# b2 of the expert layer added share by share on VectorE, and a swapped order of scores at the end of a group

### Which function is being tuned?

```python
x = x + attention(layernorm(x))     # 16 heads, softmax over 512 keys, its own residual inside
xf = layernorm(x)
probs = softmax(xf @ gate_w + gate_b)
gates, expert_idx = top_k(probs, 2)
h = relu(einsum('nc,ech->neh', xf, w1) + b1)          # E = 8, hidden 256
expert_out = einsum('neh,ehc->nec', h, w2) + b2
weights = einsum('nk,nke->ne', gates, one_hot(expert_idx, E))
x = x + einsum('ne,nec->nc', weights, expert_out)
```

### What was edited?

b2 no longer passes through TensorE. It is loaded spread over all partitions (512 KB written, behind group 7's maxima), and VectorE adds weight times b2 of one expert to the accumulator in 16 shares, each of four instructions on 128x128, at the places of two tables. The transposes of the weights, their copies on ScalarE, the b2 products and the two 128x512 additions are gone. The waits for VectorE's own additions after out0 and out1 are put only ahead of their use. Apart from that, in the second half of the first step of a group TensorE issues its pair of score tiles ahead of the transposed pair, instead of behind it.

```diff
-SMALL_AFTER_OUT = {2: "ctx1_1", 3: "attn1", 4: "out1", 5: "wT0", 6: "x2_1", 7: "b2_0", 10: "wT1", 12: "b2_1"}
+SMALL_AFTER_OUT = {2: "ctx1_1", 3: "attn1", 4: "out1", 6: "x2_1"}
+SHARES_BEFORE = {7: [(0, 3)]}
+SHARES_AFTER = {2: [(0, 0)], 3: [(0, 1), (0, 2)], 8: [(0, 4)], 9: [(0, 5), (0, 6)], 10: [(0, 7)], 11: [(1, 0), (1, 1)],
+                12: [(1, 2)], 13: [(1, 3), (1, 4)], 14: [(1, 5)], 15: [(1, 6)], 16: [(1, 7)]}
+SHARES_BY = [E * (b + 1) for b in range(B)]
...
+                if k == B2_BEHIND:
+                    sp.dma_start(b2_all[:, :, :].rearrange("p e c -> p (e c)"), d["b2"].broadcast_to([P, E * C])).then_inc(b2_in, 16)
...
                 sp.wait_ge(y_added, E * (b + 1) + (1 if tiles.start else 0))
+                sp.wait_ge(shares_added, SHARES_BY[b])
...
-                elif kind.startswith("wT"):
-                    fill(name)
-                    pe.wait_ge(weight_ready, b + 1)
-                    last = pe.transpose(small[0:QT * E, 0:P], weight[b][:, :, :].rearrange("p q e -> p (q e)"), ident[:, :])
-                elif kind == "b2":
-
-                    fill(name)
-                    pe.wait_ge(b_in, 16 * 2)
-                    last = pe.matmul(small, wT[b][:, :], b2[:, :], start=True, stop=True)
...
                 for side in range(2):
-                    if b_step:
+                    behind_max = side == 1 and t % QT == 0
+                    if b_step and not behind_max:
                         score_t(w, 2 * side)
                         score_t(w, 2 * side + 1)
...
                         score(t, 2 * side)
                         score(t, 2 * side + 1)
+                    if b_step and behind_max:
+                        score_t(w, 2 * side)
+                        score_t(w, 2 * side + 1)
...
-                if n == 6:
-                    copy_weights_turned(0)
...
-                if n == 11:
-                    copy_weights_turned(1)
...
-                dve.wait_ge(small_emptied, small_before(f"out{b}") + 1)
...
-            def add_b2(b, n):
-
-                dve.wait_ge(small_filled, small_before(f"b2_{b}") + 1)
-                dve.wait_ge(y_added, n + 1)
-                dve.tensor_tensor(acc[b][:, :, :], small_of(f"b2_{b}").rearrange("p (q c) -> p q c", q=QT), acc[b][:, :, :], ALU.add)\
-                   .then_inc(small_emptied, 1)
-                dve.wait_ge(small_emptied, small_before(f"b2_{b}") + 1)
+            def add_share(b, e, outputs):
+
+                dve.wait_ge(b2_in, 16)
+                dve.wait_ge(weight_ready, b + 1)
+                dve.wait_ge(y_added, outputs)
+                for q in range(QT):
+                    last = dve.scalar_tensor_tensor(out=acc[b][:, q, :], in0=b2_all[:, e, :], scalar=weight[b][:, q, e:e + 1],
+                                                    in1=acc[b][:, q, :], op0=ALU.mult, op1=ALU.add)
+                last.then_inc(shares_added, 1)
+                dve.wait_ge(shares_added, E * b + e + 1)
...
                 if n == 8:
-                    add_b2(0, n - Y_LAG - 1)
                     gate_weights(1)
-                if n == 13:
-                    add_b2(1, n - Y_LAG - 1)
+                for b, e in SHARES_BEFORE.get(n, ()):
+                    add_share(b, e, n - Y_LAG)
                 add_expert(n - Y_LAG)
...
+                for b, e in SHARES_AFTER.get(n, ()):
+                    add_share(b, e, n - Y_LAG + 1)
```

More of the change, by code:

```diff
@@ L83 @@
 PROBS_RING = 3
-W1_BEHIND, W2_BEHIND = (1, 2), (3, 4, 5, 6)
+W1_BEHIND, W2_BEHIND, B2_BEHIND = (1, 2), (3, 4, 5, 6), 7
 EXPERTS = B * E
@@ L236, in layer @@
         b1 = sb("b1", [P, E * FC])
-        b2 = sb("b2", [QT * E, S])
-        wT = [sb(f"wT{b}", [QT * E, P]) for b in range(B)]
+        b2_all = sb("b2_all", [P, E, C])
         gate_w = sb("gate_w", [P, E])
@@ L259, in layer @@
         w1_in, w2_in, gate_in, b_in = sem("w1_in"), sem("w2_in"), sem("gate_in"), sem("b_in")
+        b2_in, shares_added = sem("b2_in"), sem("shares_added")
         small_filled, small_emptied = sem("small_filled"), sem("small_emptied")
@@ L375, in _ @@
             sp.dma_start(b1[:, :], d["b1T"]).then_inc(b_in, 16)
-            sp.dma_start(b2[:, :], d["b2"]).then_inc(b_in, 16)
             place_group(sp, 1)
@@ L572, in pass_small @@
                 kind, _, rest = name.partition("_")
-                b = int(name[-1]) if kind in ("x2", "b2") else int(kind[-1])
+                b = int(name[-1]) if kind == "x2" else int(kind[-1])
                 small = small_of(name)
@@ L893, in copy_small @@
                 act.activation(to, small_of(name), ACT.Copy).then_inc(small_emptied, 1)
-            def copy_weights_turned(b):
-                act.wait_ge(small_filled, small_before(f"wT{b}") + 1)
-                act.activation(wT[b][:, :], small_of(f"wT{b}")[0:QT * E, 0:P], ACT.Copy).then_inc(small_emptied, 1)
             def first_lo_rows(part):
@@ L989, in _ @@
                     exp_logits(0)
-            act.wait_ge(b_in, 16 * 2)
+            act.wait_ge(b_in, 16)
             for n in range(Y_LAG, EXPERTS):
@@ L1090, in early_relu @@
                     dve.wait_ge(hidden_ready, m + 1)
-                    dve.wait_ge(b_in, 16 * 2)
+                    dve.wait_ge(b_in, 16)
                     dve.tensor_scalar(h(m), hidden_bank(m), chunk_bias(m), 0.0, ALU.add, ALU.max).then_inc(early_h_ready, 1)
@@ L1193, in _ @@
                 if t == 32:
+                    dve.wait_ge(small_emptied, small_before("out0") + 1)
                     token_scales(X1[0])
@@ L1220, in _ @@
                     add_out(1)
+                    dve.wait_ge(small_emptied, small_before("out1") + 1)
                     token_scales(X1[1])
                     normalise(X1[1], xn[1], 0)
+                for b, e in SHARES_AFTER.get(n, ()):
+                    add_share(b, e, n - Y_LAG + 1)
 def _constants():
@@ L1281 @@
     arrays["w2"] = ffn("w2")
-    per_token_tile = np.zeros((QT, E, QT, C), ffn("b2").dtype)
-    for q in range(QT):
-        per_token_tile[q, :, q, :] = ffn("b2")
-    arrays["b2"] = per_token_tile.reshape(QT * E, S)
+    arrays["b2"] = ffn("b2").reshape(1, E * C)
     for name in ("ident", "slopes", "consts"):
```

### What did one profiled run look like?

The page is one execution under the profiler, slowest core; times in us unless marked ns, Lnnn a source line. Parts: engine busy times, 40 slices in busy tenths (PEclk is TensorE's granted clock), DMA queues, the critical chain, the costliest instruction groups (busy, mean ns, idle before and its releaser), DMA issues.

```text
span 167.4 us, 3266 instructions; the slowest of 8 cores (165.6 to 167.4 us)
## 1 busy us (share of the span) xinstructions
PE 159.6 (95%) x1224; PEld 93.9 (56%) x1224; DVE 125.6 (75%) x274; ACT 106.6 (64%) x205; POOL 34.6 (21%) x54
## 2 busy tenths in 40 slices
PE   6979999999998999899999899999999999999993
PEld 2433545344433344334435324569999799987892
DVE  1877999999999999989999955494398593233534
ACT  3214657999999899988796999543435335433420
POOL 8805356849100961010010100000000000000000
PEclk9969999999999999999999999999999999999999
DMA  3860121604324130323211000000000000100001
GB/s 91 139 129 2 31 63 39 188 4 103 124 84 144 51 110 24 84 59 84 79 40 32 2 4 0 0 4 2 0 4 0 0 0 0 67 0 0 0 4 63
DMA packets 8242, 7.75 MB, mean 46 GB/s; under 512 B 1793, under 2 KB 6337, under 8 KB 8162
## 3 DMA queue, kind: packets, MB, share of 16 engines
q1 hardware_dynamic: 7744, 6.54, 14.3%
q0 software_dynamic: 192, 0.92, 2.2%
q10 hardware_dynamic: 290, 0.07, 0.2%
HBM read 4.12 MB, written 0.52 MB: 28 GB/s over the span
## 4 chain that ended last, share of the span: by engine, by line
PE 81%; DVE 6%; ACT 5%; DMA 4%; issue 1%; SPq 1%; DVEq 0%
PE PS L712 17%; PE PS L866 16%; PE PS L686 15%; PE PS L735 5%; PE PS L737 4%; PE PS L736 4%; DMA WT<-in_WT 4%; PE PS L670 4%; ACT probs L936 3%; DVE rowmax L1058 3%; PE PS L659 3%; PE PS L561 2%; PE PS L639 2%; PE PS L742 2%; PE PS L556 2%; PE PS L567 1%
## 5 line engine op out<-in xcount | busy, mean ns | idle before, releaser
L1058 DVE TENSOR_REDUCE rowmax<-PS 128x2 f32<-128x1024 f32 x64 | 74.2, 1219 | 2.6 <-PE PS L670 2.2
L936 ACT ACTIVATE probs<-PS 128x512 f32<-128x512 f32 x128 | 67.6, 597 | 5.8 <-PE PS L686 4.3
L712 PE MATMUL PS<-probs,V 128*32 128x256 f32 (+1 forms) x456 | 39.2, 417 | 1.8 <-ACT full L951 1.7
L686 PE MATMUL PS<-Qst,Kst 32*128 32x512 f32 x128 | 34.6, 494 | 0.4 <-DVE full L1066 0.2
L1006 ACT ACTIVATE probs<-PS,b 128x512 f32<-128x512 f32 x28 | 19.2, 687 | 21.9 <-PE PS L737 21.5
L670 PE MATMUL PS<-Kst,Qst 32*128 32x512 f32 x128 | 32.0, 494 | 0.0
L1140 DVE SCALAR_TENSOR_TENSOR x_in<-PS,weight,x_in 128x128 f32<-128x128 f32 x56 | 15.8, 344 | 19.5 <-PE PS L866 19.4
L686 PEld LDWEIGHTS PS<-Qst,Kst 32*128 32x128 f32 x128 | 15.5, 181 | 23.2 <-issue 12.3
L866 PEld LDWEIGHTS PS<-w,probs 128*128 128x128 f32 x224 | 26.8, 192 | 1.0
L866 PE MATMUL PS<-w,probs 128*128 128x128 f32 x224 | 27.0, 275 | 0.0
L712 PEld LDWEIGHTS PS<-probs,V 128*32 128x32 f32 x456 | 9.1, 108 | 16.4 <-ACT probs L936 13.3
(11 more groups left out here) (116 smaller groups left out, 142.2 us busy)
## 6 DMA issues: line engine op xcount, KB each, us to landing
w<-in_w SPq DMA_DIRECT2D x2, 512.0 KB, 5.1
w<-in_w SPq DMA_DIRECT2D x4, 256.0 KB, 3.0
Kst<-whole_hi SPq DMA_DIRECT2D x14, 64.0 KB, 2.1
Qst<-whole_hi SPq DMA_DIRECT2D x14, 64.0 KB, 2.1
x_in<-in_x SPq DMA_DIRECT2D x2, 256.0 KB, 5.5
Kst<-whole_lo SPq DMA_DIRECT2D x7, 64.0 KB, 2.1
Qst<-whole_lo SPq DMA_DIRECT2D x7, 64.0 KB, 2.1
WT<-in_WT SPq DMA_DIRECT2D x1, 256.0 KB, 7.2
```

The lines of the kernel that those rows point to most:

```text
L686: pe.matmul(st_bank(J * w + i), Kst[b][rows, g, q * P:(q + 1) * P], Qst[b][rows, g, :], start=True, stop=True).then_inc(st_ready, 1)
L712: last = pe.matmul(ctx_bank[32 * j:32 * j + 32, queries], values[:, at:at + 32], probs[:, w % PROBS_RING, j, queries], start=first, stop=l ...
L936: act.activation(probs[:, w % PROBS_RING, B_HEADS[i], :], st_bank(n), ACT.Exp)\
L1058: dve.reduce_max(rowmax[k % 2][:, 2 * p:2 * p + 2, q], PS[:, 2 * p:2 * p + 2, :], AX_X).then_inc(max_taken, 1)
```

### How long did it take before?

| what | value |
|---|---|
| time, median of 3 runs | 176.95 us (168.93, 176.95, 183.69) |
| time of the profiled execution | 169.56 us |
| its span, slowest of 8 cores | 167.4 us (the cores: 165.6 to 167.4) |
| PE busy | 159.6 us, 95% of the span |
| DVE busy | 125.6 us, 75% |
| ACT busy | 106.6 us, 64% |
| POOL busy | 34.6 us, 21% |
| mean granted TensorE clock, by core | 0.988 to 1.0 |

### Faster or slower?

Run time went down by 0.74%.

The changed kernel takes 168.47 us in the median of its runs (167.24 to 182.28); the kernel before, run beside it, 170.82 us (168.93 to 183.69). These medians are swollen by a few disturbed executions on either side, in which some cores ran longer at a lower granted clock; every ratio and every median from here on leaves such executions out. The ratio is 0.9926, with a 95% interval of 0.9902 to 0.9949: the change makes the kernel 0.74% faster, about 1.25 us of 169.3 us (by the interval 0.9 to 1.7 us). That is less than 2%, and more than the measurement's uncertainty.

A forecast was written before the change was run, and what follows sets the result against it. TensorE was taken to bound the expert stage, VectorE to be tightest in attention. The stage's 1.0 us (2.7 saved, 1.7 given back) plus attention's 0.7 made 1.7 us off 169: about 167.5 us, range 165.3 to 175.0.

The forecast's parts named there:

- TensorE's 2.7 us: Expert stage: a transpose, b2's product and a longer next hidden matmul leave TensorE's chain, 1.36 us per batch, 2.7 us in all.
- The end on VectorE: Last three outputs: shares (1, 6) and (1, 7) delay the additions by 0.55 and 1.15 us, giving back 1.7 us.
- 0.7 us for the order of the scores: Attention: the swap hands VectorE scores some 0.5 us earlier at six places; of at most 1.7 us, 0.7 counted.
- The strongest way to the other side: Attention: later exponentials hold back TensorE, six group ends cost 0.7 us more each; 173 us; slower by over 2%: 0.06.
- the price of a share: VectorE, expert stage: one share priced at 1.15 us, from four instructions of a like size taking 1.13 us.

### Why was the prediction right in direction and wrong in size?

- **The main cause of the outcome.** The kernel is faster because b2 no longer takes time of TensorE in the expert stage, where TensorE never rests: from the first output product to the last it took 52.6 us before and 49.9 us after. Two thirds of these 2.7 us are given back at the end. There VectorE, which adds each expert's output to the result, does the last two of its 16 shares (a share is weight times b2 of one expert, added in four instructions) among the last additions: the last addition starts 2.4 us after the last product, for 0.6 us before. With the last two shares left out it was 0.6 us again, and with b2's shares but the old order of the scores the stage took 49.9 us too.
- **TensorE's 2.7 us: right.** The prediction added a transpose of 0.11 us, b2's product of 1.05 us and a slower next matmul of 0.20 us per batch. The stage shortened by just this on every core.
- **The end on VectorE: right, a little small.** It was priced at 1.7 us and measured 1.9. A share takes 1.14 us, and 0.03 to 0.13 us stand between any two pieces of the chain at the end. That it is the place that costs was shown by a control: with two shares left out about two thirds through the stage VectorE waited 2.01 us for TensorE's next product, where it had not waited before, and the kernel was no faster (ratio 0.9934, interval 0.9908 to 0.9959).
- **The step that failed: 0.7 us for the order of the scores.** The prediction counted on 0.7 us from giving VectorE its second pair of scores of a group earlier. With that swap alone the kernel took 0.999 of the time before (0.996 to 1.002) and the last exponential came about 0.1 us earlier. It took VectorE's waits for scores at the ends of six groups, 0.41 us at one of them, as time that comes free. First, at the place that the swap bears on, VectorE had waited in four of these six groups only, 1.2 us in all, and not the 1.7 us out of which the prediction took its 0.7. Second, much of the wait went one pair further: VectorE got the second pair of scores sooner, and the next one was late by 0.26 us, while the waits of TensorE's weight loads for ScalarE's exponentials, ahead of the transposed pairs, grew from 6.0 to 7.2 us on the core looked at. In a loop in which VectorE, ScalarE and TensorE wait for one another each round, 0.4 us at one point were worth 0.1 us two groups on.
- **A cost that was not in the sum: the load of b2.** The prediction has no term for it, and gives no reason. But with it, the DMA that places the low part of the last group's maxima was issued 0.35 us later, and TensorE, which comes to wait there in both kernels, waited 0.70 us for 0.22. With the load moved to an early group (the third of eight) both went back, and the last exponential came 0.3 us earlier on seven of eight cores; the time of the whole kernel did not show it (ratio 0.9953, interval 0.9926 to 0.998). Why a load that is issued behind this DMA delays it stays open. One thing fits: in every kernel a fetch of instructions by DMA starts about when the high part's DMA is issued. On every core of the four kernels with the late load the fetch that the others show some 7 us ahead of it is missing, and one follows 1.7 to 2.8 us behind it. So the code of the program lies otherwise against its fetches; that this causes the delay is not shown.
- **What else moved in attention.** The last row maximum comes 0.3 us earlier than before. The swap alone shows 0.1 us of this, and the shares with the old order of the scores 0.2 us (77.6 to 77.7 us after the first, for 77.8 to 77.9 on seven of eight cores before). A part of the 0.2 us is a wait that is gone: the changed kernel no longer waits for its own addition right after the attention output is added, and the next maximum started 0.61 us after the start of that addition for 0.73. That wait was not put back by itself.
- **The sum.** In the span it is 2.7 us less, 1.9 us more and 0.1 us more in attention: 0.7 us saved; the prediction had 1.7 us. A further 0.37 us fell outside the span: the time less the slowest core's span is 2.1 to 2.3 us in every execution of the kernel before, median 2.18 us, and 1.75 to 1.97 us in those of all kernels with the shares, median 1.8 us. With the swap alone its median was 2.17 us, so it comes with the shares. Together 1.1 us, of the measured 0.74% or 1.25 us, whose interval is 0.9 to 1.7 us. So about a third of the gain is one that the prediction did not have, and that the measured gain comes as near to its 1.7 us as it does is in part luck. What makes up these 0.37 us stays open.
- **The strongest way to the other side,** later exponentials that hold back TensorE at each group's end, did not come about: the waits of TensorE's weight loads for exponentials grew, but the swap alone left the way to the last exponential as long as before or 0.1 us shorter.
- **Where the Trainium skill bears on the price of a share.** The Trainium skill, page "VectorE: DVE Perf Modes", section "The TRN2 errata — SBUF-src ops pay a fixed extra latency per instruction", says that such an operation pays a fixed cost per instruction, and gives (N + 151) / 0.96 ns for a two-operand fp32 addition of N elements. For N = 512 that is 691 ns, and the trace before agrees with 693 ns for a 128x512 subtraction in SBUF. By the same formula four instructions of 128 would take an estimated 1.16 us; the trace after shows 1.14 us for a share. So a share costs 1.6 times what one instruction over the same 512 elements takes; it is split in four because each group of 128 elements has its own weight.

### What carries over to other kernels?

Work that is moved off the bounding engine is free only as long as the other engine catches up before the end. Look at the last few outputs. There the bounding engine stops, nothing hides the other's work, and what stands among the last pieces is paid for: here 2.3 us of shares among the last three additions cost 1.9 us, while the same amount some outputs earlier cost nothing. A wait in a loop of engines that are all near their limit is not a sum that can be taken off: ask where it will stand next. And where an effect is smaller than the scatter of the slowest core, compare the stages core by core.

### What did the runs show of the hardware?

Some cores lose about 1.3 us at the start. In the profiled execution of the kernel before, TensorE of core 3 was granted 0.50 of its clock, 1.2 GHz, from 10 to 12 us, and that of core 0 1.00, that is 2.4 GHz, with the same program (columns: PE, PEld, DVE, ACT, POOL, clock, DMA; core 3 first, then core 0). From 4 to 8 us TensorE had been busy for 4.00 us on core 3 and 3.81 us on core 0; from 8 to 10 us, as the clock began to fall on core 3, for 1.43 and 1.61 us.

```profile
10.00:12.00 2.00, 1.64 (x2) 0.84 (x3) 1.86 (x13) 0.00 (x0) 0.00 (x0) 0.50 0.27 79
```

```profile
10.00:12.00 2.00, 2.00 (x6) 1.06 (x7) 1.62 (x12) 0.86 (x2) 0.16 (x1) 1.00 0.16 49
```

Of the 56 cores in the seven traces of this study 19 show this fall. Their first row maximum starts at 14.5 to 15.3 us (once at 16.9), that of the other cores at 13.0 to 14.3 us (the medians are 14.8 and 13.5 us). Which cores it hits changes from one execution to the next, 0 to 5 of eight in these traces, and in five of the seven traces the slowest core was one that was hit. No run removes this fall. Ratios of whole times here carry 0.2% to 0.6% of uncertainty, while stages agree within 0.1 to 0.2 us on most cores; the fall is likely a part of the reason, which is argued and not shown.
